# Linear attention inside a fused block: prefix sums over all key-value pairs replaced by scores in chunks of 64

### What does this kernel compute?

```python
def attn(x, ...):
    y = xp[:, 0:Tv] * w_dw[:, 0] + xp[:, 1:Tv + 1] * w_dw[:, 1] + xp[:, 2:Tv + 2] * w_dw[:, 2]
    x = x + jnp.einsum('btd,ed->bte', y, w_pw)
    qkv = jnp.einsum('btd,ed->bte', x, w_qkv).reshape(Bv, Tv, 3, H, Dh)
    q, k, v = (qkv[:, :, 0], qkv[:, :, 1], qkv[:, :, 2])
    q_phi = jax.nn.elu(_apply_rope(q, sin, cos)) + 1.0
    k_phi = jax.nn.elu(_apply_rope(k, sin, cos)) + 1.0
    kv_prefix = jnp.cumsum(k_phi[..., :, None] * v[..., None, :], axis=1)
    k_prefix = jnp.cumsum(k_phi, axis=1)
    num = jnp.einsum('bthd,bthdm->bthm', q_phi, kv_prefix)
    denom = jnp.sum(q_phi * k_prefix, axis=-1, keepdims=True)
    attn = jnp.einsum('btd,ed->bte', (num / (denom + 1e-06)).reshape(Bv, Tv, d), w_o)
    delta = x - jnp.concatenate([x[:, :1], x[:, :-1]], axis=1)
    x = x + jax.nn.sigmoid(jnp.einsum('btd,ed->bte', delta, w_gate) + b_gate) * attn
    h = _layernorm(x) * ln_g + ln_b
    gw = jax.nn.softmax(jnp.einsum('btd,ed->bte', h, w_moe_gate), axis=-1)
    hid = jax.nn.silu(jnp.einsum('btd,efd->btef', h, w1) + b1)      # 4 experts, all tokens
    return x + jnp.einsum('bte,bted->btd', gw, jnp.einsum('btef,edf->bted', hid, w2) + b2)

h = _layernorm(x) * (1 + ca) + sa
x = x + ga * attn(h, ...)
h = _layernorm(x) * (1 + cb) + sb
x = x + gb * ffn(h, ...)    # top 2 of 8 experts: rows scattered, gelu MLP, rows gathered
```

### What was edited?

Attention by chunks of 64 tokens. Queries and keys of a tile are both transposed; ScalarE copies the queries four times, each with another head of a group of four kept and the rest times zero. Scores of all heads come from eight products of 32 rows by 64 columns of the array, are masked on VectorE, and are multiplied by the values in 32 products of 64 rows by 32 columns, on top of which the sums of past chunks are added by two products of full height. Denominators come from running sums of the keys; their reciprocals are widened by ScalarE, transposed, and applied on the transposed result, so that the transpose of the result goes. Value tiles have zeros between their heads, set once. The constants' products in the steps are placed anew (86 before, 20 after), and those ahead of the second mixture are now in four runs, each behind a wait for a group of scattered rows.

```diff
-M1 = DH + 1
-CH = M1 * D
-NH9 = M1 * HEADS
+HQ = 4
+CHUNK = P // 2
+VP = HQ * (P + DH)
...
-        state = sb("state", [P, NH9])
-        nd = sb("nd", [P, 2, NH9])
+        sc = sb("sc", [P, 2, HEADS * CHUNK])
+        qT = sb("qT", [P, 2, P])
+        kT = sb("kT", [P, P])
+        qm = sb("qm", [P, HQ, P])
+        state = sb("state", [P, 2, 2, D])
+        prod = sb("prod", [P, P])
+        ksum = sb("ksum", [P, 2])
...
+        def values(t):
+            return vp[:, t // BT % 2, t % BT, :].rearrange("p (i c) -> p i c", i=HQ)[:, :, 0:P] \
+                .rearrange("p i (a c) -> p i a c", c=32)[:, :, :, 0:DH]
+        def sums_of(t):
+            return scb[:] if t % 3 == 2 else state[:, t % 3]
+        def by_head(ap):
+            return ap.rearrange("p (a i m) -> p i a m", a=4, i=HQ)
...
-                a_.activation(vx[:, blk % 2, j, 0:D].rearrange("p (m h) -> p m h", m=DH),
-                              ps[:, qkv_bank(t), 2 * D:3 * D].rearrange("p (h m) -> p m h", m=DH), ACT.Copy) \
+                a_.activation(values(t), by_head(ps[:, qkv_bank(t), 2 * D:3 * D]), ACT.Copy) \
                     .then_inc(qkv_ready, 1)
...
             def qT_evac(t):
                 act.wait_ge(qT_ps, t + 1)
+                if t >= 1:
+                    act.wait_ge(score_ps, 4 * t)
                 if t >= 2:
-                    act.wait_ge(tail_ps, t - 1)
...
+                    act.wait_ge(num_ps, 8 * (t - 1))
+                a_.activation(qT[:, t % 2, :], ps[:, B_Q, 0:P], ACT.Copy)
+                a_.activation(kT[:], ps[:, B_Q, P:2 * P], ACT.Copy).then_inc(qT_ready, 1)
+                act.wait_ge(qT_ready, t + 1)
+                for i in range(HQ):
+                    last = a_.activation(qm[:, i, :], qT[:, t % 2, :], ACT.Copy,
+                                         scale=c_sb[:, C_Q4 + i:C_Q4 + i + 1])
+                last.then_inc(qm_ready, 1)
+            def rden_widen(t):
+                act.wait_ge(rden_ready, t + 1)
+                a_.activation(rx.rearrange("p (h m) -> p h m", m=DH),
+                              rden[:, 1, :, None].broadcast_to([P, HEADS, DH]), ACT.Copy).then_inc(rx_ready, 1)
+            def rT_evac(t):
+                act.wait_ge(rT_ps, t + 1)
+                if t >= 1:
+                    act.wait_ge(att_ready, t)
+                a_.activation(rT[:], ps[:, B_Q, 0:P], ACT.Copy).then_inc(rT_ready, 1)
...
-            def outer(t):
...
+            def sums_read_(t):
+                first = t % TPB == 0
+                dve.wait_ge(sums_ps, t + 1)
+                both = ps[:, B_M, 0:2 * D].rearrange("p (k c) -> p k c", k=2)
+                mask = headmask[:, None, :].broadcast_to([P, 2, D])
+                if first:
+                    v.tensor_tensor(sums_of(t), both, mask, ALU.mult).then_inc(state_ready, 1)
                 else:
-                    dve.wait_ge(qkv_ready, BT * blk + BT)
...
+                    a = step(v.tensor_tensor(delta[:], both, mask, ALU.mult))
+                dve.wait_ge(qT_ready, t + 1)
                 if t >= 1:
-                    dve.wait_ge(att_ready, t)
...
+                    dve.wait_ge(sums_read, t)
+                    dve.wait_ge(den_ps, t)
+                v.scalar_tensor_tensor(prod[:], ps[:, B_M, 2 * D:3 * D], ksum[:, t % 2:t % 2 + 1],
+                                       qT[:, t % 2, :], ALU.add, ALU.mult).then_inc(prod_ready, 1)
+                dve.wait_ge(prod_ready, t + 1)
+                n_ = (t + 1) % 2
+                if (t + 1) % TPB:
+                    v.tensor_tensor(ksum[:, n_:n_ + 1], ps[:, B_M, 3 * D - 1:3 * D], ksum[:, t % 2:t % 2 + 1], ALU.add) \
+                        .then_inc(sums_read, 1)
                 else:
-                    v.tensor_copy(state[0:1, 0:1], state[0:1, 0:1]).then_inc(state_ready, 1)
-                dve.wait_ge(cum_read, t + 1)
+                    v.memset(ksum[:, n_:n_ + 1], 0.0).then_inc(sums_read, 1)
+                if not first:
+                    after(a)
+                    dve.wait_ge(state_ready, t)
+                    v.tensor_tensor(sums_of(t), delta[:], sums_of(t - 1)[:, 1:2, :].broadcast_to([P, 2, D]),
+                                    ALU.add).then_inc(state_ready, 1)
+            def reciprocals(t):
+                dve.wait_ge(den_ps, t + 1)
+                a = step(v.tensor_scalar(rden[:, 0, :], ps[:, B_Q, 0:HEADS], DEN_EPS, None, ALU.add))
                 after(a)
-                a = step(v.tensor_reduce(nd[:, 0, :], qp[:].rearrange("p (c d) -> p c d", d=DH), AX.X, ALU.add))
...
+                v.reciprocal(rden[:, 1, :], rden[:, 0, :]).then_inc(rden_ready, 1)
+            def scores_evac(t):
+                dve.wait_ge(score_ps, 4 * (t + 1))
+                v.tensor_tensor(sc[:, t % 2, :].rearrange("p (g q) -> p g q", q=CHUNK),
+                                ps[:, B_KV:B_KV + 2, :].rearrange("p b (g q) -> p (b g) q", q=CHUNK),
+                                causal[:, None, :].broadcast_to([P, HEADS, CHUNK]), ALU.mult).then_inc(score_ready, 1)
+            def result(t):
+                blk, j = divmod(t, BT)
+                dve.wait_ge(num_ps, 8 * (t + 1))
+                dve.wait_ge(rT_ready, t + 1)
+                if j == 0 and blk >= 1:
+                    dve.wait_ge(og_ps, blk)
+                v.tensor_tensor(attT[:, j * P:(j + 1) * P].rearrange("p (k q) -> p k q", k=2),
+                                ps[:, B_KV:B_KV + 2, 0:CHUNK],
+                                rT[:].rearrange("p (k q) -> p k q", k=2), ALU.mult).then_inc(att_ready, 1)
...
-                if s + 1 < TILES and (f != 3 or b == 0):
-                    outer(s + 1)
+                if s < TILES:
+                    reciprocals(s)
+                    scores_evac(s)
+                if f == 3 and live(b - 1):
+                    mix_a(b - 1)
                 if f == 0 and b + 1 == LAST:
                     conv_taps(b + 1)
+                if s == BT + 2:
+                    split2(0)
+                if s + 1 < TILES and f != 3:
+                    sums_read_(s + 1)
...
-            def q_transpose(t):
+            def keys_queries(t):
                 wait_phi(pe, t)
                 claim(B_Q, qT_ready, t + 1)
-                m.transpose(ps[:, B_Q, 384:512], phi[:, t // BT % 2, t % BT, 0:D], ident).then_inc(qT_ps, 1)
...
+                for i in range(2):
+                    last = m.transpose(ps[:, B_Q, i * P:(i + 1) * P], phi[:, t // BT % 2, t % BT, i * D:(i + 1) * D], ident)
+                last.then_inc(qT_ps, 1)
+            def sums(t):
+                blk, j = divmod(t, BT)
+                wait_phi(pe, t)
+                pe.wait_ge(qkv_ready, 1 if t == 0 else BT * blk + BT)
+                claim(B_M, sums_read, t + 1)
+                k_, v_ = phi[:, blk % 2, j, D:2 * D], values(t)
+                mm(ps[:, B_M, 2 * D:3 * D], k_, tri)
+                mm(by_head(ps[:, B_M, D:2 * D]), k_, v_)
+                mm(by_head(ps[:, B_M, 0:D]), k_[0:CHUNK], v_[0:CHUNK]).then_inc(sums_ps, 1)
+            def denominators(t):
+                pe.wait_ge(prod_ready, t + 1)
+                claim(B_Q, rden_ready, t + 1)
+                mm(ps[:, B_Q, 0:HEADS], prod[:], headones).then_inc(den_ps, 1)
+            def scores(t):
+                pe.wait_ge(qm_ready, t + 1)
+                claim(B_KV, score_ready, t + 1)
+                claim(B_KV + 1, score_ready, t + 1)
+                for r in range(2):
+                    if r == 1:
+                        denominators(t)
+                        pe.wait_ge(half_ps, 4 * (t + 1))
+                    for a in range(2):
+                        rows_ = slice(32 * (2 * r + a), 32 * (2 * r + a) + 32)
+                        for h in range(2):
+                            q_ = slice(CHUNK * h, CHUNK * h + CHUNK)
+                            o = ps[q_, B_KV + a, 256 * r:256 * r + 256].rearrange("p (i q) -> p i q", i=HQ)
+                            last = mm(o, kT[rows_, q_], qm[rows_, :, q_])
+                            last.then_inc(half_ps if r == 0 else score_ps, 1)
+            def numerators(t):
+                first = t % TPB == 0
+                pe.wait_ge(state_ready, t + 1)
+                pe.wait_ge(score_ready, t + 1)
+                claim(B_KV, att_ready, t + 1)
+                claim(B_KV + 1, att_ready, t + 1)
+                if not first:
+                    mm(ps[:, B_KV, 0:CHUNK], sums_of(t - 1)[:, 1, :], qT[:, t % 2, 0:CHUNK], stop=False)
+                mm(ps[:, B_KV + 1, 0:CHUNK], sums_of(t)[:, 0, :], qT[:, t % 2, CHUNK:P], stop=False)
+                for i in range(HQ):
+                    for a in range(4):
+                        g = 8 * (a % 2) + 4 * (a // 2) + i
+                        for h in range(2):
+                            rows_ = slice(CHUNK * h, CHUNK * h + CHUNK)
+                            c = i * P + 32 * a
+                            last = mm(ps[32 * a:32 * a + 32, B_KV + h, 0:CHUNK],
```

(91 more changed lines are left out.)

193 lines of the change are left out of this document (57 added, 136 removed).

### What did one profiled run look like?

One profiled execution on the slowest core, in us unless ns is written; L12 is line 12 of the kernel. 1 busy time (PEld: TensorE's weight loads), 2 busy tenths in 40 slices (PEclk: granted clock), 3 DMA queues, 4 the chain that ended last, 5 costly groups with the idle time before them and its releaser, 6 DMA issues.

```text
span 338.3 us, 5284 instructions
## 1 busy us (share of the span) xinstructions
PE 287.0 (85%) x1792; PEld 227.2 (67%) x1792; DVE 221.7 (66%) x713; ACT 144.8 (43%) x277; POOL 124.1 (37%) x145
## 2 busy tenths in 40 slices
PE   7999879875999899989899989999629799999900
PEld 5564554553768677767887679889626689999800
DVE  4389999978489869499853744565880735456206
ACT  3374442479443648044453564654000555333200
POOL 3201661490202030413003174454768326456730
PEclk9999999999899999999999999999957799999975
DMA  7996021000300000000000001001111412311148
GB/s 250 404 384 256 0 62 65 0 2 0 125 0 2 0 3 1 0 3 0 2 0 0 3 24 42 0 27 43 40 40 49 128 47 74 101 33 45 51 132 271
DMA packets 12202, 22.90 MB, mean 68 GB/s; under 512 B 1936, under 2 KB 6416, under 8 KB 11536
## 3 DMA queue, kind: packets, MB, share of 16 engines
q1 hardware_dynamic: 8976, 16.98, 14.4%
q0 software_dynamic: 2048, 4.25, 3.8%
q10 hardware_dynamic: 1152, 1.33, 1.1%
HBM read 13.02 MB, written 9.54 MB: 67 GB/s over the span
## 4 chain that ended last, share of the span: by engine, by line
PE 55%; DVE 14%; issue 8%; ACT 8%; POOL 7%; DMA 6%; ACTq 1%; POOLq 0%; DVEq 0%
PE ps L1304 51%; POOL line L422 3%; DMA wide<-chosen 2%; DMA wmod_sb<-in_wmod 2%; DVE qp L912 1%; PE ps L1642 1%; ACT xm L496 1%; POOL rstd L391 1%; DVE nd L929 1%; DVE phi L886 1%; ACT hid L626 1%; POOL phi L419 1%; PE ps L1326 1%; DMA phi<-line 1%; DVE kv L904 1%
## 5 line engine op out<-in xcount | busy, mean ns | idle before, releaser
L1304 PE MATMUL ps<-w_sb,hid 128*128 128x128 f32 x448 | 52.8, 276 | 0.6 <-DVE acc L1008 0.6
L1304 PEld LDWEIGHTS ps<-w_sb,hid 128*128 128x128 f32 x448 | 51.7, 192 | 1.8 <-DVE acc L1008 0.9
L626 ACT ACTIVATE hid<-ps,s_sb 128x512 f32<-128x512 f32 x56 | 37.5, 684 | 19.4 <-PE ps L1304 18.9
L1304 PE MATMUL ps<-h2h,w1h 128*128 128x512 f32 x80 | 36.5, 456 | 4.6 <-ACT hid L626 4.3
L422 POOL DMA_INDIRECT line<-h3r,dest_i x32 | 31.3, 979 | 16.0 <-issue 8.5
L1304 PE MATMUL ps<-h2l,w1h 128*128 128x512 f32 x80 | 32.1, 401 | 0.0
L1304 PE MATMUL ps<-h2h,w1l 128*128 128x512 f32 x80 | 32.0, 400 | 0.0
L1304 PE MATMUL ps<-kv,c_sb 128*128 128x512 f32 x64 | 30.4, 597 | 1.3 <-DVE qp L912 1.3
L1304 PEld LDWEIGHTS ps<-wd_sb,hid 128*128 128x128 f32 x256 | 29.7, 192 | 0.8 <-ACT hid L297 0.2
L912 DVE TENSOR_TENSOR qp<-ps,phi 128x1024 f32<-128x1024 f32 x16 | 19.5, 1218 | 16.1 <-PE ps L1304 16.1
L1304 PE MATMUL ps<-wd_sb,hid 128*128 128x128 f32 x256 | 30.0, 275 | 0.0
(11 more groups left out here) (219 smaller groups left out, 573.9 us busy)
## 6 DMA issues: line engine op xcount, KB each, us to landing
line<-wuh SPq DMA_DIRECT2D x8, 262.0 KB, 13.4
phi<-line SPq DMA_DIRECT2D x8, 262.0 KB, 2.7
wd_sb<-in_w_down SPq DMA_DIRECT2D x1, 2048.0 KB, 12.7
chosen<-wuh SPq DMA_DIRECT2D x4, 512.0 KB, 11.0
wst<-in_w_up SPq DMA_DIRECT2D x2, 1024.0 KB, 5.0
x_sb<-in_x SPq DMA_DIRECT2D x4, 256.0 KB, 7.8
wst<-in_w SPq DMA_DIRECT2D x1, 1024.0 KB, 8.7
w_sb<-in_w SPq DMA_DIRECT2D x1, 1024.0 KB, 9.4
```

The costliest lines, as they stand in the source:

```text
L626: a_.activation(hidden(e, u % FC), ps[:, B_UP[u % 2], :], ACT.Silu, bias=s_sb[:, c:c + 1]).then_inc(hid_ready, 1)
L1304: return m.matmul(o, l, r, start=start, stop=stop)
```

### What were the times without the change?

| what | before |
|---|---|
| time, median of 3 | 340.07 us |
| profiled execution: its time, span | 340.13 us, 338.3 us |
| TensorE matmul busy | 287.0 us (85%), 1792 instructions |
| VectorE busy | 221.7 us (66%), 713 instructions |
| ScalarE busy | 144.8 us (43%), 277 instructions |
| GpSimd busy | 124.1 us (37%), 145 instructions |
| chain that ended last | TensorE 55%, VectorE 14%, issue 8%, ScalarE 8% |
| product with the queries (L912), mean of one | 1218 ns |

### What did the forecast say?

VectorE was taken to set the pace in the seven early attention tiles, TensorE in those beside experts. The sum was 340 - 12 (early) + 9 (late: 8, and 1 for ScalarE) - 2 (second experts) = 335 us, range 324 to 349.

### Did it help?

Change in run time: +20.0%.

The changed kernel takes 409.86 us (median of 4 runs, 406.06 to 412.75) against 340.01 us before, a ratio of 1.1998 with a 95% interval of 1.1946 to 1.2050. That is far outside the forecast range.

A forecast was written before the change was run, and what follows sets the result against it.

The forecast's parts named there:

- VectorE sheds 2.6 us a tile, 42 in all: Attention tiles: VectorE loses its outer product (1282 ns) and reduction over 1152 columns (1344 ns), some 18 us in seven early tiles.
- Some 12 us of that are gained in the seven early tiles: Attention without experts, up to about 75 us: VectorE's 18 us relief shrinks to 12 through TensorE's load and the handovers.
- 8 us lost beside experts, and 1 for ScalarE: Nine later tiles: TensorE's up to 13 us more, less some 5 us of waits for VectorE; ScalarE's copies hurt near 85 us.
- TensorE does 1 to 1.5 us more per tile: Attention tiles: triangular products go (1.9 us); small products, about 7 us in sequence, come in, half of them taken to overlap.
- The strongest way to the other side (350 us): Small products hardly overlap, TensorE waits at handovers: 3 us a tile beside experts, 27 less 5; chance of slower 0.35.
- The dropped constants: Early tiles: 66 warming products go from TensorE, counted as relief within the 12 us gain, with no size of its own.
- 2 us from the four runs of constants before the second experts: Ahead of the second experts: split waits and constants were to save 2 us.

### Why was the prediction wrong?

The forecast was 335 us, faster; the kernel took 409.86 us against 340.01. The main cause is that TensorE, which sets the pace, now waits for ScalarE and VectorE several times in each tile of attention, for inputs and for PSUM banks to be read, and that its granted clock falls to half behind such waits. With TensorE's attention freed of both kinds of wait, its instructions, shapes and order kept, the kernel took 362.50 us: 47 of the 70 us are the waits with what they do to the clock. In the profiles, from 20 us to the end of the last tile, 67 us more are 16 us of work at full clock, 32 of low clock and 19 of idle time.

- **VectorE sheds 2.6 us a tile, 42 in all.** The parts were right: the outer product and the wide reduction went, and the mask takes 1197 ns where the product with the queries took 1218. VectorE's busy time fell by 31 us and no more, since sums of past chunks, denominators and two clearings of the value tiles (1.9 us each, not counted in the forecast) came in.
- **Some 12 us of that are gained in the seven early tiles.** This step failed, and it is the step that turned the sign. It took the time of a stage to follow the engine that was busiest. The seventh tile's result came at 106.9 us in place of 73.3, a loss of 34 us: 1 of work at full clock, 20 of low clock and 13 of idle time. Once VectorE was relieved, the length of the chain of handovers set the pace: transposes, ScalarE's copies, four masked copies (390 ns each, where 273 were assumed for a copy), scores, denominators, reciprocals, widening, a transpose, a copy back, the product. Much of it goes through single buffers and few PSUM banks, so TensorE, with instructions in a fixed order, waits at several of them. The forecast named the long chain and took 6 us for it. With both kinds of wait taken away the seventh result came at 85.9 us, so 21 of the 34 us are those waits. Even then nothing was gained: before the change TensorE was idle 8.5 us between 20 and 73 us, less than the 12 us forecast, and its work there did not fall (44.5 us at full clock before, 45.6 after).
- **8 us lost beside experts, and 1 for ScalarE.** This step failed as well: the nine tiles lost 33 us. The work, taken as up to 13 us more, is 15 us more at full clock; 12 us of low clock and 6 of idle time come on top, which were put at nothing. Of the 5 us of waits for VectorE that were to go there, the profile before lists 1.7 us. ScalarE's copies came to the 1.7 us a tile that were forecast (144.8 to 171.8 us busy), but they stand in the chain of every tile and not near 85 us alone.
- **TensorE does 1 to 1.5 us more per tile.** Near in size, and for a different reason. At full clock a tile's attention takes 1.51 us for scores and denominators, 1.04 for the numerators, 1.20 for transposes and sums and 0.30 for the reciprocals, 4.05 in all, against 2.43 us for the old products and about 0.5 for two transposes; over 16 tiles that is 18 us, less 7 for the dropped constants. The new small products were taken at half of 7 us, and that sum did not follow from its own floor: 8, 32 and 2 products at 0.24 us each are 10 us. They took 25.1 and 15.1 us over 16 tiles, 2.5 us a tile at the clock they had. So the gain from array tiles was larger than assumed, and what was left out (denominators, sums, reciprocals) made up for it, which was luck. With the full array in place of the tiles the kernel took 416.73 us. The added work is real: 14 of its 16 us stay when the waits are gone.
- **The clock was left out.** No term of the sum had it, though the rows before showed it at 0.83 from 80 to 90 us, where TensorE was idle 4 us of 10. In the changed kernel TensorE stood 2.13 us for the reciprocals, up to 49.66 us, and behind it the clock fell from 1.00 to 0.50, that is from 2.4 to 1.2 GHz. With more products of constants at the handovers of the first eight tiles the clock went from 0.71 to 0.96 between 20 and 60 us, and the kernel took 398.46 us in spite of the work added. The Trainium skill, "TensorE: Matmul & The Clock Gate", in its part on the clock gate, says that the throttled state is the default and that activity releases it; the two windows agree.
- **The strongest way to the other side (350 us) had the right mechanism, and only beside experts.** It had TensorE waiting at each handover there, 27 us less 5, where 33 were lost, and blamed the small products as well, which were not to blame. For the early tiles it kept the gain of 12 us, where 34 were lost. A handover is not priced by its work or its length: without the division, which takes one transpose of 0.3 us a tile and two copies away, the kernel took 387.39 us, by its ratio to the kernel before 25 us less than the changed kernel; and with the two transposes next to each other merely parted by other work, which took 2.7 us of waiting away, it took 401.71 us, 11 less by the same measure.
- **The dropped constants.** 66 fewer were counted as easing TensorE. In the old attention dropping them cost 0.4% (342.25 us), so it hardly needed them. The new attention, where TensorE waits, is another matter: with more constants at its handovers it took 398.46 us in place of 409.86.
- **2 us from the four runs of constants before the second experts.** The part behind attention took 159.6 us in place of 160.7, so about 1 us.

One remedy at a time gave little: constant inputs alone 394.84 us, no bank waits alone 395.32 us, both 362.50 us. Whoever is late with an input is late with reading the bank too, so that either kind of wait stands in for the other. The Trainium skill, "PSUM — Partial Sum Buffer", on bank collisions, says that accesses of two engines are to be guarded by bank and group of 32 partitions, or simply by bank, and not by address. No run here shows a collision, but every wait for a bank in this kernel is such a guard.

Open: how much of the remaining 14 us of low clock in the run without waits belongs to ScalarE, which has about 1.7 us more work a tile there; that was not tried.

### What carries over to other kernels?

Before moving work off a busy engine, write down for one pass of the loop every point where the engine that comes next in line will wait for another, for an input or for a PSUM bank to be read, and what else stands in that other engine's queue at the time; a saving on the busiest engine is only worth what that chain leaves, and at most the idle time that the next engine had. Price a wait of TensorE by what follows it at half clock as well. And when taking away waits to find a cause, take inputs and banks together, since either hides behind the other.

### What did the runs show of the hardware?

The 32 products of a tile with the values, each on 64 rows by 32 columns of the array, left 64 records, 0.79 us from the first to what follows, 12 ns apart:

```profile
134.78 0.33 PE L1336 MATMUL ps<-qT,scb 128*128 128x64 f32 x2
135.03 0.86 PE L1336 MATMUL ps<-sc,vp 64*32 64x64 f32 x64
135.82 1.16 PE L1336 MATMUL ps<-b_sb,gwT 128*128 128x128 f32 x8
```

One such product thus costs 0.025 us, where in the kernel before a full fp32 product of 4 columns takes 0.24 us (32 records in 3.9 us). The Trainium skill, "TensorEngine Tiling (Array Packing)", under key properties, says that different tiles load weights and multiply in parallel; the trace agrees. It also says there that a change of the tiling drains the array; here the 64 records begin 0.25 us after two full records that take 0.12 us each, so hardly any of that is seen.

ScalarE's copy with a scale per partition (L598, 128 by 128) has a mean of 390 ns, SBUF to SBUF. The plain copy takes 273 ns from PSUM, and 296 ns where the run without waits let it read SBUF. In a row of four the scaled copies take 1.28 us in all, 0.32 us each.
